# Conv 2 of a graph network: ScalarE's order, the product order on TensorE, and the order of two stores

**Profiler page.** One profiled execution on the slowest core, in us unless ns is written; L12 is line 12 of the kernel. 1 busy time (PEld: TensorE's weight loads), 2 busy tenths in 40 slices (PEclk: granted clock), 3 DMA queues, 4 the chain that ended last, 5 costly groups with the idle time before them and its releaser, 6 DMA issues. The chain is left out here.

```text
span 3725.5 us, 59156 instructions
## 1 busy us (share of the span) xinstructions
PE 2958.6 (79%) x15721; PEld 2469.3 (66%) x15721; DVE 2601.0 (70%) x6384; ACT 1912.1 (51%) x2847; POOL 2131.0 (57%) x1619
## 2 busy tenths in 40 slices
PE   8133399999999967777667667667665999999999
PEld 2022288888888856556556556556554888888888
DVE  9899688888888856776676676676674444454444
ACT  0366477777777645555555555555554333333333
POOL 0122377777777656666666666666664555555553
PEclk9999999999999988888888888888887999999999
DMA  3599888888888657776776676776665999999997
GB/s 114 198 411 418 307 210 215 220 216 212 216 217 215 184 167 207 204 218 201 207 218 197 202 222 199 205 215 202 200 205 185 286 286 290 288 287 286 288 289 211
DMA packets 321119, 867.71 MB, mean 233 GB/s; under 512 B 78801, under 2 KB 79987, under 8 KB 321064
## 3 DMA queue, kind: packets, MB, share of 16 engines
q1 hardware_dynamic: 190120, 682.00, 50.3%
q0 software_dynamic: 130944, 185.08, 27.6%
HBM read 653.10 MB, written 307.81 MB: 258 GB/s over the span
## 5 line engine op out<-in xcount | busy, mean ns | idle before, releaser
L828 POOL DMA_INDIRECT gathered<-H,idx x1062 | 1547.2, 1457 | 607.3 <-DVE idx L1002 304.1
L895 ACT ACTIVATE ahi<-agg 128x1024 fp32r<-128x1024 f32 x354 | 363.4, 1027 | 1300.6 <-PE agg L1184 1113.9
L1177 PE MATMUL agg<-ident,gathered 128*128 128x128 f32 x2832 | 421.8, 298 | 502.0 <-DMA gathered<-H,idx 501.9
L1203 PE MATMUL out<-Whi,ahi 128*128 128x512 f32 x2832 | 792.1, 402 | 0.0
L1203 PE MATMUL out<-Wlo,ahi 128*128 128x512 f32 x2832 | 766.6, 393 | 0.0
L1203 PE MATMUL out<-Whi,alo 128*128 128x512 f32 x2832 | 760.3, 390 | 0.1
L1177 PEld LDWEIGHTS agg<-ident,gathered 128*128 128x128 f32 x2832 | 366.8, 154 | 568.1 <-DMA gathered<-H,idx 530.2
L1008 DVE TENSOR_TENSOR vlo<-gathered,vhi 128x512 fp32r<-128x512 f32 x354 | 244.4, 690 | 638.4 <-ACT vhi L889 445.4
L1203 PEld LDWEIGHTS out<-Wlo,ahi 128*128 128x128 f32 x2832 | 539.5, 191 | 120.7
L1203 PEld LDWEIGHTS out<-Whi,alo 128*128 128x128 f32 x2832 | 531.5, 188 | 112.9 <-DVE alo L1016 0.5
L1203 PEld LDWEIGHTS out<-Whi,ahi 128*128 128x128 f32 x2832 | 528.8, 196 | 92.6
(11 more groups left out here) (168 smaller groups left out, 3262.3 us busy)
## 6 DMA issues: line engine op xcount, KB each, us to landing
gathered<-H SPq DMA_DIRECT2D x351, 512.0 KB
H<-ho SPq DMA_DIRECT2D x250, 512.0 KB, 9.5
x<-in_x_dram SPq DMA_DIRECT2D x165, 512.0 KB, 8.7
X<-x SPq DMA_DIRECT2D x117, 512.0 KB
x<-X SPq DMA_DIRECT2D x117, 512.0 KB
out_dram<-conv SPq DMA_DIRECT2D x117, 512.0 KB
H<-x SPq DMA_DIRECT2D x48, 512.0 KB, 9.6
gathered<-H,idx POOLq DMA_INDIRECT x1062
```

Source lines behind the costliest of these rows:

```text
L828: pool.indirect_dma_start(rows, None, H[q][0:N, :], bass.IndirectOffsetOnAxis(ap=idx[p.slot(4)][:, c:c + 1], axis=0), bounds_check=N - 1, ...
L895: nc.scalar.activation(Ahi[p.slot(2)][:, :], Agg[p.slot(2)][:, :], ACT.Copy)\
L1177: nc.tensor.matmul(agg[:, (2 * f + j) * P:(2 * f + j + 1) * P], own[:, j, fs], ident[:, :], is_transpose=True, start=(f % 2 == 0 and j == ...
L1203: m = nc.tensor.matmul(o, a[u][:, c:c + P], w[q][:, f, :], start=(n == 0 and second), stop=(not second and n == 3 * KD - 1), skip_group_ch ...
```

**Starting point.**

| | before |
|---|---|
| median of 3 runs | 3725.81 us |
| lowest, highest | 3725.04, 3727.47 us |
| profiled execution, its own time | 3727.32 us |
| its span | 3725.5 us |
| mean granted TensorE clock | 0.928 |
| PE, DVE busy | 79%, 70% |
| POOL, ACT busy | 57%, 51% |

**Reference program.**

```python
h = relu(layernorm(x))
g = gcn_conv(h, W1, b1)                      # conv 1
g = gelu(layer_norm(g, gamma1, beta1))
g = gcn_conv(g, W2, b2)                      # conv 2
g = layer_norm(g, gamma2, beta2)
x = x + gelu(g + h)                          # x2 in the kernel
h = relu(layernorm(x))
x = x + gcn_conv(h, W, b)                    # conv 3

def gcn_conv(x, W, b):                       # with self-loops
    out = segment_sum(dinv[s] * dinv[d] * (x @ W)[s], d)
    return out + b
```

**Change tried.** All of it acts in conv 2. SyncE issues the store of x2 of pair p-1 ahead of the store of H of pair p-2. ScalarE converts the left-over rows of pair p+4 at the end of its turn, where it converted those of p+3 in the middle; it computes relu of x for p+2 rather than p+1; and it takes the squares of x2 of pair p-1, one turn after that pair's gelu, where it took those of p-2. TensorE issues the bias product (root by B3) of both tiles first, then the two high-part products of both tiles, and the low-part products of both tiles last; so the first tile ends later and the second as before. Conv 1 and conv 3 keep their order of products in a function that is written anew.

```diff
@@ -809,10 +809,10 @@
                             load_root(known, p.after(3), 3)
                         if has(known, 2):
                             load_x(known, p.after(2), 2)
+                        if has(known, -1):
+                            store_x(known, p.after(-1), -1)
                         if has(known, -lag):
                             store_h(known, p.after(-lag), -lag)
-                        if has(known, -1):
-                            store_x(known, p.after(-1), -1)
                     turn(sp, body)
 
                     for stored in ([] if third else [ho_out]) + ([] if first else [xo_out]):
@@ -967,20 +967,22 @@
                             if second:
                                 high(p.after(1))
                                 over_high(p.after(2))
-                                relu_x(0, p)
+                                for k in range(2):
+                                    relu_x(k, p.after(k))
+                                over_high(p.after(3))
                         if second:
-                            if has(known, -2):
-                                squares(p.after(-2))
-                            if has(known, 1):
-                                relu_x(of(known, 1), p.after(1))
                             if has(known, 2):
                                 high(p.after(2))
-                            if has(known, 3):
-                                over_high(p.after(3))
+                            if has(known, -1):
+                                squares(p.after(-1))
                             if has(known, -2):
                                 relu_x2(of(known, -2), p.after(-2))
                             if has(known, 0):
                                 gelu(p)
+                            if has(known, 2):
+                                relu_x(of(known, 2), p.after(2))
+                            if has(known, 4):
+                                over_high(p.after(4))
                             return
                         if has(known, 1):
                             high(p.after(1))
@@ -1186,29 +1188,40 @@
                                                      start=False, stop=(part is Vlo), skip_group_check=True)
                         m.then_inc(agg_done.sem, 1)
 
-                    def multiply(p, j, known):
-
-                        o, u = Out[2 * p.slot(2) + j][:, :], p.slot(2)
+                    def product(p, j, a, w, stop=False):
+
+                        for f in range(KD):
+                            c = (2 * f + j) * P
+                            m = nc.tensor.matmul(Out[2 * p.slot(2) + j][:, :], a[p.slot(2)][:, c:c + P], w[q][:, f, :],
+                                                 start=False, stop=stop and f == KD - 1,
+                                                 skip_group_check=True)
+                        return m
+
+                    def multiply(p):
+
                         pe.wait_ge(hi_done.sem, hi_done.upto(p))
-                        if not second:
+                        for j in range(2):
                             pe.wait_ge(seeded.sem, seeded.upto(p, j + 1))
-                        elif known is None or known >= 2:
-                            pe.wait_ge(cg_done.sem, cg_done.upto(p.after(-2), j + 1))
-                        n = 0
-                        for a, w in ((Ahi, Whi), (Ahi, Wlo), (Alo, Whi)):
-                            if a is Alo:
-                                pe.wait_ge(lo_done.sem, lo_done.upto(p))
-                            for f in range(KD):
-                                c = (2 * f + j) * P
-                                m = nc.tensor.matmul(o, a[u][:, c:c + P], w[q][:, f, :],
-                                                     start=(n == 0 and second),
-                                                     stop=(not second and n == 3 * KD - 1),
-                                                     skip_group_check=not second)
-                                n += 1
-                        if second:
-                            pe.wait_ge(root_in.of(p), root_in.upto(p))
-                            m = nc.tensor.matmul(o, root[p.slot(4)][:, j, :], B3[:, :], start=False, stop=True)
-                        m.then_inc(main_done.sem, 1)
+                            product(p, j, Ahi, Whi)
+                            product(p, j, Ahi, Wlo)
+                            pe.wait_ge(lo_done.sem, lo_done.upto(p))
+                            product(p, j, Alo, Whi, stop=True).then_inc(main_done.sem, 1)
+
+                    def multiply_second(p, known):
+
+                        pe.wait_ge(root_in.of(p), root_in.upto(p))
+                        for j in range(2):
+                            if known is None or known >= 2:
+                                pe.wait_ge(cg_done.sem, cg_done.upto(p.after(-2), j + 1))
+                            nc.tensor.matmul(Out[2 * p.slot(2) + j][:, :], root[p.slot(4)][:, j, :], B3[:, :],
+                                             start=True, stop=False, skip_group_check=True)
+                        pe.wait_ge(hi_done.sem, hi_done.upto(p))
+                        for j in range(2):
+                            product(p, j, Ahi, Whi)
+                            product(p, j, Ahi, Wlo)
+                        pe.wait_ge(lo_done.sem, lo_done.upto(p))
+                        for j in range(2):
+                            product(p, j, Alo, Whi, stop=True).then_inc(main_done.sem, 1)
 
                     def body(p, known):
                         if known == 0:
@@ -1216,8 +1229,7 @@
                         if has(known, 1):
                             aggregate(p.after(1))
                         if has(known, 0):
-                            for j in range(2):
-                                multiply(p, j, known)
+                            multiply_second(p, known) if second else multiply(p)
                     turn(pe, body)
 
             for flag in (idx_made, sv_made, vhi_done, vlo_done, agg_done, hi_done, lo_done, main_done):
```

**Effect.** Faster: a run takes 6.6% less time than it did.

The changed kernel takes 3480.68 us (median of 4 runs, 3475.94 to 3482.27) against 3725.43 us for the kernel before (4 runs): ratio 0.9345, 95% interval 0.9328 to 0.9361, so 245 us less.

The account below looks back on a forecast made before the run. Conv 2 was taken as bound by a ring waiting for gathered rows. An earlier x2 store could win at most 2.5 us by 59 rounds, 150 us; a quarter, 36 us, was expected: 3690 us, between 3605 and 3750.

Parts of the forecast that it names:

- a ring that waits for gathered rows: Conv 2: TensorE idle 298.1 of 1000 us, always for gathered rows; a pair takes 12.66 us, waits come once in two pairs.
- the early conversion of the left-over rows: Conv 2, ScalarE: left-over rows split early, but GpSimd was waiting for the statistics, not for them; worth nothing.
- the order of the products: Conv 2, TensorE: the new product order moves no end of a second tile; worth nothing.
- the traffic beside the gather: Conv 2: H, x2, own rows and x go out into the gather's 8.1 us; H now leaves some 3.8 us later.
- the slower side: Conv 2: x2 in the other gather's flight and late loads cost 0.7 us a round, 41 us: 3767 us; chance 0.22.
- the x2 store: Conv 2, SyncE: x2 leaves 8 us earlier, ahead of the next critical gather; 512 KB, about 2.5 us, at most 150 us.
- a quarter of it: Conv 2: the share of the at most 150 us over 59 rounds that is expected as gain, 36 us.
- the other gather: Conv 2: the gather in the other half of the round takes over as the limit, leaving 36 us of 150 us.
- x2 stored earlier: Conv 2, SyncE: x2, stored behind H at 2040.98, leaves 8 us earlier, ahead of the next critical gather's backlog.

**Why the forecast had the direction and not the size.**

The main cause: in conv 2 ScalarE now takes the squares of x2 of the pair just before, for which it first waits for VectorE's mean, where it took those of an older pair, so H, which follows the squares, is stored some microseconds later, and the own rows and x behind it on SyncE's queue as well. The gather for which TensorE waits is then issued ahead of these three transfers instead of with them, and the time from the end of its last issue to TensorE's start on its rows, its flight, is 3.5 us instead of 8.1 us in the rounds looked at (medians from 1700 to 2500 us: 3.4 and 7.5). That happens once in two pairs, in a ring of gather, aggregation, products, statistics and power, each of which waits for the one before; a round went from about 25.3 to 20.9 us, and 59 rounds of 4.4 us are 260 us, against 245 us measured. That one call of the squares, moved alone in the kernel before, took it from 3724 to 3437.6 us; the whole change with that call put back took 3698.65 us. So nearly the whole gain hangs on that call.

- That conv 2 is a ring that waits for gathered rows, and not a busy engine: right. TensorE's wait fell from 3.77 to 1.70 us a pair and that is nearly all of the gain.
- That the early conversion of the left-over rows is worth nothing: right. With it undone the kernel took 3479.7 us, against 3480.7 with it. The reason given, that GpSimd waited for the statistics and not for these rows, was only half so: before it waited 141.3 us in 800 for the rows and 103.4 us for the statistics. In the changed kernel with only the squares put back the first wait was gone and the second had grown to 224.8 us.
- That the order of the products is worth nothing: right within the measurement; with TensorE's old order it took 3486.1 us (ratio 0.9350, interval to 0.9371).
- That the traffic beside the gather is what changes: right, and here the step failed. The forecast saw that H leaves 3.8 us later and holds the loads behind it, and gave that no size as a gain; it counted the late loads on the slower side alone. It sized only the x2 store, 512 KB or 2.5 us, as the most that a round could win, and then took a quarter of it, 0.6 us. The term left out measured 4.6 us in the round shown (4.1 us by the medians, 242 us over 59 rounds): H and the own rows, 1 MB, went from ahead of the end of the gather's last issue to behind it, and x, 0.5 MB, from 1.1 to 3.6 us behind it. Letting SyncE store H a turn later, so that the burst left early again at unchanged ScalarE order, made the flight 7.5 us and the kernel 3680.2 us.
- That the other gather would take over as the limit, so that three quarters of the gain would be given back: wrong. Waits over 2 us still come about once in two pairs (38 in 77, from 1700 to 2500 us of the changed kernel). The transfer engines had had little to do in that half of the round (81, 59 and 0 GB/s in three windows from 2034 to 2040 us), and the work that moved fitted there; the DMA share in conv 2 rose from 0.69 to 0.85.
- That x2 stored earlier helps, by leaving ahead of the gather that TensorE waits for: the runs speak against it. x2 did not leave that gather: it was issued 1.9 us before the end of the last issue, and 2.0 us before it in the changed kernel. The squares alone, with x2 behind H, took 3437.6 us; with the early x2 store and the new product order added it was 3479.7 us, some 40 us more by either time or ratio. As the product order shows no effect, this is likely the early x2 store; the median flight from 1700 to 2500 us is 3.0 us without it and 3.4 us with it, which over 59 rounds is 25 us of the 40. This is inferred from two runs; the store order was not tried by itself. The forecast had named x2 in a gather's flight for the slower side, as one of two causes of 41 us together; it took from the gain instead of turning it.

By the Trainium skill, "DMA: Bandwidth & Descriptors", section on queues, rings and completion order, each DMA engine goes round-robin between the queues that have work for it, so a gather on one queue shares an engine with bulk on another while both have work there. The trace agrees as far as it goes, with 8.1 us of flight beside the burst and 3.0 to 3.5 us without most of it; no run here shows the order of single packets.

One thing was mis-sized in the tests too: holding back the loads alone, in the kernel before, was expected to win 120 to 300 us and won 82. H and x2 stayed ahead of the end of the gather's last issue, and the loads did not go behind it either but left 4.5 and 5.6 us ahead of it (flight 5.9 us).

**What to carry to other kernels.**

Where a ring of engines waits for a small, late transfer, ask what bulk traffic is issued in the microseconds around it, and by what wait; a bulk store that an engine releases a little later can be worth more than any instruction saved. Size it by all the bytes that change sides of that transfer, not by the one store named in the change, and look in the windows for stretches in which the DMA engines stand empty: they show how much can move. A change of order on a computing engine can act through a queue that only follows it, so test it with the queue's order alone.

**What the runs showed of the hardware.**

The copy of indices on VectorE, 128 by 3 elements, takes 0.15 us alone and up to 1.9 us beside GpSimd's additions, ending with them. The kernel after, timeline:

```profile
1998.97 3.02 POOL L856 TENSOR_TENSOR r<-r,vec 128x512 f32<-128x512 f32 x2
...
2000.14 1.89 DVE L1004 COPY idx<-rows_from 128x3 int32 x1
...
2002.62 1.04 POOL L863 TENSOR_TENSOR small<-small,neg_half 128x4 f32<-128x4 f32 x1 [0.63 <-DVE small L1042]
...
2014.31 0.15 DVE L1004 COPY idx<-rows_from 128x3 int32 x1
```

GpSimd ended its two additions at 2001.99 and the copy ended at 2002.03, and the power at 2002.62 waits for VectorE's statistics behind that copy; this is so in every second pair, with copies of 0.7 to 1.9 us. The Trainium skill, "SBUF — State Buffer", section on SBUF's two separate sides, says that a VectorE instruction in a two-port mode and an instruction of GpSimd take a shared port pair by an exclusive lock, which the first to start holds for the whole instruction. The trace agrees in that the copy ends 0.04 us after GpSimd; in which mode it runs is not shown.

TensorE's granted clock fell during the long wait in the kernel before, from 1.00 in the window from 2026 to 2028 us to 0.50, its level of 1.2 GHz, in that from 2030 to 2032 us. The first eight transposes after it took 1.97 us, and those of the next pair, without a wait before them, 1.03 us:

```profile
2044.14 1.03 PE L1177 MATMUL agg<-ident,gathered 128*128 128x128 f32 x8
```

In the kernel with the squares alone, where TensorE had been idle 2.44 us, they took 1.09 us. So a shorter wait can give something in the work after it too. In the changed kernel that is little: of the 2.19 us a pair that it gained, 0.12 us at most is not waiting for rows.
